# Attention on one core: two half-filled score units share a bank, 18 steps a quad in place of 20, three sets of probabilities

## The chip, the cores and the metric

One Trainium2 chip, one of its cores. The metric is the device time of one execution in microseconds (us), lower is better; of the kernel before three runs are shown, and their median counts. Beside them there is one profiled execution, of which the hardware profiler recorded every instruction and every DMA. All rows below are of that one.

## The reference, cut to what matters

The kernel computes four layers on x of 16 x 1024 x 256: a state-space layer, a feed-forward layer, an attention layer, a feed-forward layer, each on the normalised x and added to it. The change lies in the attention alone:

```python
x_proj = x @ Wqkv + bqkv
q = x_proj[:, :, :C].reshape(B, n_head, T, hd)          # 16 heads of 16, without a transpose
k = x_proj[:, :, C:2 * C].reshape(B, n_head, T, hd)
v = x_proj[:, :, 2 * C:].reshape(B, n_head, T, hd)
att = jnp.einsum('bhtd,bhsd->bhts', q, k) * (1.0 / jnp.sqrt(jnp.float32(hd)))
att = jnp.where(causal, att, jnp.float32(-jnp.inf))
att = jax.nn.softmax(att, axis=-1)
y = att @ v
y = jnp.transpose(y, (0, 2, 1, 3)).reshape(B, T, C)
return y @ Wproj + bproj
```

Since the reshape has no transpose, a head's 1024 positions are the 16 channel groups of 64 tokens: token t of a head holds positions 16 t to 16 t + 15. The scores of a head are a causal 1024 x 1024 triangle.

## The kernel before, in words

The attention is written engine by engine, in program order, with semaphores set by hand. Its main loop takes 16 batches of four **quads**, 64 in all. A quad is four heads; two of them lie on the partitions 0 to 63 (row half g = 0) and two on 64 to 127 (g = 1), and a head is named by g and by p, its column half of the stack. A matmul of one row half can run beside one of the other.

The scores are made twice. The **first pass** (`first_piece`, L1958) makes them with queries on the partitions, so that VectorE can take each row's maximum (`maxima`, L1719 and L1722). The **second pass** (`second_piece`, L1980) makes them with keys on the partitions and the maximum subtracted by a 49th row. `masked` (L1928) adds the causal mask to the diagonal blocks of a bank by two small matmuls. ScalarE's `exponentiate` (L1839) writes the probabilities of a bank to SBUF, and `times_v` (L2008) multiplies them with V into one of two halves of the result, in `o_ps`.

A **unit** is what one head has in one PSUM bank of up to 512 columns, and two tables say which key blocks and which tokens stand in it: `PASS1` (9 units a head) and `PASS2` (10 units a head, units 2 and 9 with 256 columns, the others with 512). A quad's **slot** is a walk of `STEPS` = 20 steps: step 2u + p makes unit u of the two heads of column half p, first of row half 0, then of row half 1. What TensorE does in one step for one row half is called a block here. Beside each block of the second pass stands a block of the first pass of a later quad in the other row half, by `first_pass_at`: units 4 to 17 of the next quad in steps 0 to 13, units 0 to 3 of the quad after that in the last four steps. In the 20 steps this leaves steps 14 and 15 without a first-pass block. After the first block of an odd step comes the times V of the unit before (`times_v(u)` in step 2u + 3, the last one in step 1 of the next quad's slot); after the first block of some steps comes an event (`x_events`): a projection of the next batch's queries and keys or V, the transposes of a finished half, or the output projection. Events stand at fixed step numbers and differ among the four slots of a batch.

Three PSUM banks rotate for each pass. A second-pass block waits for the exponentials of three blocks before (`second_wait`), a first-pass block for the maxima of three blocks before (`first_wait`). At steps 0 and 1 `second_wait` waits besides for `max_moved`: the quad's row maxima, which VectorE transposes after unit 8 and after unit 17 of the first pass, and which SP moves into the 49th row by eight DMAs each (`move_max`, L1417). SP's queue is in order as well; in it stand the loads of the staged queries and keys (L1397), of V (L1410), of x (L1375) and of the residual (L1424), and the stores (L1386, L1403, L1428), sorted by step numbers. GpSimd lays out the staged queries and keys (L1555) and splits projections into two parts (L1541, L1543).

There are two sets of probabilities, `probs[u % 2]`, and `exponentiate` waits until the times V of two units before is done.

Of the kernel before, what the change touches and what calls it, by code (L numbers as in the profile page):

```python
# [15 lines left out]
ACT = mybir.ActivationFunctionType  # L16
AX = mybir.AxisListType

P = 128
# [3 lines left out]
CH = 512  # L23
# [1173 lines left out]
def attention_phase(nc, sem, identf, identb, x2, x3, wqkv, bqkv, wproj, bproj, qk_scratch, v_scratch):  # L1197
# [4 lines left out]
    HD = 16  # L1202
    HT = 64
    BT = P // HD
    NBLK = HT // BT
# [9 lines left out]

    PASS1 = [[(7, 0, 32)], [(7, 32, 64)], [(6, 0, 32)], [(6, 32, 56), (0, 0, 8)], [(5, 0, 32)],
             [(5, 32, 48), (1, 0, 16)], [(4, 0, 32)], [(4, 32, 40), (2, 0, 24)], [(3, 0, 32)]]
    PASS2 = [[(0, 0, 32)], [(1, 8, 32), (3, 24, 32)], [(2, 16, 32)],
             [(0, 32, 64)], [(1, 32, 64)], [(2, 32, 64)], [(3, 32, 64)], [(4, 32, 64)],
             [(5, 40, 64), (7, 56, 64)], [(6, 48, 64)]]  # L1220
    FIRST_U2, LAST_U2 = (0, 3), (2, 9)
    UNITS1, UNITS2 = 2 * len(PASS1), len(PASS2)
    STEPS = 2 * UNITS2
    LEAD = 4
# [46 lines left out]
    with ExitStack() as ctx:  # L1271
        def sb(n, shape, dt=F32):
            return ctx.enter_context(nc.sbuf_tensor("att_" + n, shape, dt))
# [7 lines left out]
        vs = [sb(f"vs{s}", [P, CH * HD // P, 32]) for s in range(2)]  # L1281
        above = sb("above", [P, CH], BF16)
        full = [sb(f"full{k}", [P, CH]) for k in range(FULLS)]
        probs = [[sb(f"probs{k}_{i}", [P, CH]) for i in range(4)] for k in range(2)]
        o_sb = sb("o", [P, 2, CH])
        y_sb = sb("y", [P, KT, L // P, P])
        yT = [sb(f"yT{k}", [P, KT, 2 * P]) for k in range(2)]
# [74 lines left out]
        def s2_use(q, step, g):  # L1362

            return 2 * STEPS * q + 2 * step + g
# [6 lines left out]
        with nc.Block() as block:  # L1371
# [457 lines left out]
            def _(act):  # L1829
                a = nc.scalar.activation  # L1830

                def exponentiate(quad, q, step, g, old):
                    u, p = step // 2, step % 2
                    act.wait_ge(s2_full, 2 * STEPS * quad + 2 * step + g + 1)
                    if g == 0 and (old or u >= 2):
                        act.wait_ge(pv_done, UNITS2 * quad + u - 1)
                    n = sum(HD * (t1 - t0) for _, t0, t1 in PASS2[u])
                    bank = s2_ps[s2_use(q, step, g) % 3]
                    a(probs[u % 2][2 * g + p][:, 0:n], bank[:, 0:n], ACT.Exp).then_inc(exp_done, 1)  # L1839

                def project(hb, j, index):
                    bank = x_bank(index)
# [71 lines left out]
            def _(pe):  # L1914
                mm = pe.matmul

                def rows_of(stack, g, n, p, t0, t1):
                    at = NBLK * P * p
                    return stack[GROUP * g:GROUP * g + n, at + HD * t0:at + HD * t1]
# [12 lines left out]
                def diagonals(unit, end):  # L1932

                    cols, col = [], 0
                    for blk, t0, t1 in unit:
                        w = HD * (t1 - t0)
                        if (t1 == BT * (blk + 1)) if end else (t0 == BT * blk):
                            cols.append(col + w - P if end else col)
                        col += w
                    return cols  # L1940
# [21 lines left out]
                        last.then_inc(s1_full, 1)  # L1962

                def second_wait(quad, q, step, g, first):
                    use = s2_use(q, step, g)
                    if use >= 3 or not first:
                        before = 3 if use >= 3 else (1, 4, 4)[use]
                        pe.wait_ge(exp_done, 2 * STEPS * quad + 2 * step + g - before + 1)
                    if step < 2 and g == 0:
                        pe.wait_ge(max_moved[step % 2], 128 * (quad + 1))  # L1970

                def second_piece(buf, step, g, k):

                    u, p = step // 2, step % 2
                    if k >= len(PASS2[u]):
                        return
                    j, t0, t1 = PASS2[u][k]
                    bank = s2_ps[s2_use(buf, step, g) % 3]
                    col, w = sum(HD * (u1 - u0) for _, u0, u1 in PASS2[u][:k]), HD * (t1 - t0)
                    last = mm(bank[:, col:col + w], rows_of(ks[buf], g, SHIFT + 1, p, BT * j, BT * (j + 1)),  # L1980
                              rows_of(qs[buf], g, SHIFT + 1, p, t0, t1), start=k == 0,
                              stop=k == len(PASS2[u]) - 1 and not diagonals(PASS2[u], False))
                    if k == len(PASS2[u]) - 1:
# [9 lines left out]
                def times_v(quad, q, turn, u, old):  # L1993
                    s, half = q // 2, 0 if u <= LAST_U2[0] else 1
                    if u == FIRST_U2[0] and old:
                        pe.wait_ge(o_free, 2 * quad)
                    if u == FIRST_U2[1]:
                        pe.wait_ge(o_free, 2 * quad + 1)
                    pe.wait_ge(exp_done, 2 * STEPS * quad + 4 * u + 4)
                    if u == 0 and q % 2 == 0:  # L2000
                        pe.wait_ge(v_loaded[s], 16 * (turn + 1))
                    col = 0
                    for n_piece, (j, t0, t1) in enumerate(PASS2[u]):
                        w = HD * (t1 - t0)
                        for i in range(4):
                            head = 4 * (i // 2) + 2 * (q % 2) + i % 2
                            first_t = 32 * half
                            last = mm(o_ps[32 * i:32 * i + 32, HD * (t0 - first_t):HD * (t1 - first_t)],  # L2008
                                      vs[s][:, NBLK * head + j, :], probs[u % 2][i][:, col:col + w],
                                      start=(u == FIRST_U2[half]),  # L2010
                                      stop=(u == LAST_U2[half] and n_piece == len(PASS2[u]) - 1))
                        col += w
                    last.then_inc(pv_done, 1)

                def project(hb, s, j, index):
# [106 lines left out]
                pe.wait_ge(loaded, 16 * len(loads))  # L2122
                run(pe, sequence)
                times_v(4 * NB - 1, 3, NB - 1, UNITS2 - 1, True)
                pe.wait_ge(s1_free, 2 * UNITS1 * 4 * NB)
                pe.wait_ge(exp_done, 2 * STEPS * 4 * NB)
# [13 lines left out]
                for r in range(4):  # L2140
                    pe.wait_ge(yT_done, r + 1)
                    for t in range(2):
                        for f in range(KT):
                            last = mm(tail_out[r][:, t * D:(t + 1) * D], tail_yT[r][:, f, t * P:(t + 1) * P], wp[:, f, :],
                                      start=(f == 0), stop=(f == KT - 1))
# [53 lines left out]
```

## Time and profile before

| | us |
|---|---|
| median of the three runs (lowest, highest) | 3928.14 (3921.84, 3932.45) |
| span of the profiled execution | 3930.1 |
| TensorE busy | 3667.3 (93%) |
| VectorE busy | 2960.1 (75%) |
| ScalarE busy | 2237.0 (57%) |
| GpSimd busy | 1663.9 (42%) |
| main loop of the attention, first to last second-pass matmul | 1076.7 to 3301.7 |

Of the profiled execution its span is known, from the first to the last instruction. It lies within the three runs' times, 2 us above their median. Busy times are unions of the instructions' times, and matmuls overlap, so the share of TensorE says that it was hardly ever without a matmul, and not that its array was full. In the timeline rows below a start is given in us from the span's start; consecutive equal instructions are merged; an idle time before a row stands in brackets with what ended it, and where a wait is for several semaphores that name is a guess.

### The profile page before, as it was taken

To read this page: it belongs to the slowest core of one execution; us is meant where nothing else is said; L and a number is where in the kernel's file an instruction comes from. 1 tells how busy PE (TensorE), PEld (TensorE's weight loads), DVE (VectorE), ACT (ScalarE), POOL (GpSimd) and SP (SyncE) were. 2 spreads that over 40 slices of the span, in tenths; PEclk is the share of its full clock that TensorE was granted. 3 is DMA by queue.
4 is the path that set the end of the run, shared out by engine and by line. 5 is a ranking of instruction groups with operands and counts; after the bars stand their busy time and mean duration, and the time that the engine had idled before them with its cause. 6 is when DMAs were issued, how large, how long until landed. Compare 5 with 4: busy or idle time off the path is not lost. (4 is left out here: it accounts for less than half of the span.)

```text
span 3930.1 us, 77952 instructions
## 1 busy us (share of the span) xinstructions
PE 3667.3 (93%) x26062; PEld 2353.8 (60%) x26062; DVE 2960.1 (75%) x9275; ACT 2237.0 (57%) x4407; POOL 1663.9 (42%) x2027
## 2 busy tenths in 40 slices
PE   6998999998689999999999999999999997999997
PEld 5887766665445555555555555555555554666664
DVE  8998577675677788788778878878877884576675
ACT  1100565555166666666666666666666665556654
POOL 2332132333445555554555545556455520132323
PEclk9999999999699999999999999999999998999999
DMA  2333122111877776877768777687876752121211
GB/s 71 102 101 103 43 65 65 46 57 35 158 112 114 112 117 107 121 109 115 123 108 116 117 112 118 105 126 104 117 122 110 101 71 61 34 69 60 65 39 49
DMA packets 701469, 361.31 MB, mean 92 GB/s; under 512 B 305072, under 2 KB 668080, under 8 KB 701104
## 3 DMA queue, kind: packets, MB, share of 16 engines
q1 hardware_dynamic: 701104, 356.65, 50.8%
q8 instruction: 204, 3.34, 0.4%
q14 instruction: 161, 1.32, 0.2%
HBM read 204.49 MB, written 150.99 MB: 90 GB/s over the span
## 5 line engine op out<-in xcount | busy, mean ns | idle before, releaser
L1839 ACT ACTIVATE att_probs<-att_s 128x512 f32<-128x512 f32 (+1 forms) x2560 | 1319.3, 557 | 755.3 <-PE att_s L1928 430.9
L1719 DVE CUSTOM_DVE_ANT_0 att_s<-att_s,att_above 128x384 f32<-128x384 f32 (+3 forms) x2048 | 958.0, 514 | 189.0 <-PE att_s L1958 188.9
L1980 PE MATMUL att_s<-att_qs,att_ks 49*128 49x512 f32 (+3 forms) x3072 | 917.9, 388 | 90.0 <-ACT att_probs L1839 29.1
L1958 PE MATMUL att_s<-att_ks,att_qs 48*128 48x512 f32 (+3 forms) x3072 | 964.2, 407 | 5.8 <-DVE att_maxima L1722 3.7
L1980 PEld LDWEIGHTS att_s<-att_qs,att_ks 49*128 49x128 f32 x3072 | 459.7, 185 | 650.9 <-ACT att_probs L1839 433.6
L1722 DVE TENSOR_REDUCE att_maxima<-att_s 128x1 f32<-128x512 f32 x1024 | 668.8, 682 | 225.6 <-PE att_s L1958 219.3
L2008 PE MATMUL att_o_ps<-att_probs,att_vs 128*32 128x512 f32 (+3 forms) x6144 | 632.1, 499 | 0.5 <-ACT att_probs L1839 0.5
L1958 PEld LDWEIGHTS att_s<-att_ks,att_qs 48*128 48x128 f32 x3072 | 487.6, 188 | 25.1 <-DVE att_maxima L1719 8.0
L1097 PE MATMUL ffn_h2p<-ffn_h,ffn_w 128*128 128x512 f32 x768 | 363.3, 595 | 3.0 <-ACT ffn_h L968 0.9
L1928 PE MATMUL att_s<-att_mask,att_places 64*128 64x64 bf16 (+1 forms) x3072 | 332.5, 205 | 0.0
L1719 DVE DVE_READ_ACCUMULATOR2_ANT att_maxima<- 128x1 f32 x2048 | 290.0, 142 | 0.0
L946 ACT ACTIVATE ffn_uv<-ffn_uvp 128x512 f32<-128x512 f32 x256 | 153.1, 598 | 238.1 <-PE ffn_uvp L1072 238.1
L1612 POOL TENSOR_TENSOR att_x_res<-att_x_res,att_bp_row 128x512 f32<-128x512 f32 x60 | 76.2, 1285 | 420.6 <-DMA att_x_res<-x 419.7
L1555 POOL CAST att_qs<-att_staged 113x1024 fp32r<-113x1024 f32 x128 | 251.9, 1991 | 0.0
L976 ACT ACTIVATE ffn_h<-ffn_turned,ffn_b 128x512 f32<-128x512 f32 x384 | 241.9, 683 | 13.5 <-PE ffn_turned L1088 11.6
L1555 POOL CAST att_ks<-att_staged 113x1024 fp32r<-113x1024 f32 x126 | 249.4, 1992 | 0.0
L968 ACT ACTIVATE ffn_h<-ffn_h2p,ffn_b 128x512 f32<-128x512 f32 x192 | 131.9, 687 | 196.1 <-PE ffn_h2p L1097 196.1
L2008 PEld LDWEIGHTS att_o_ps<-att_probs,att_vs 128*32 128x32 f32 x6144 | 134.2, 108 | 161.1 <-issue 121.7
L1088 PEld LDWEIGHTS ffn_turned<-identf,ffn_uv 128*128 128x128 f32 x1536 | 174.5, 142 | 75.6 <-issue 53.9
L2036 PE MATMUL att_x_ps<-att_xnT,att_wqkv 128*128 128x512 f32 x714 | 198.0, 413 | 17.5 <-POOL att_xnT L1543 17.5
L158 ACT ACTIVATE ssm_xnT<-ssm_turned 128x512 fp32r<-128x512 f32 x64 | 34.9, 595 | 313.2 <-PE ssm_turned L166 313.2
L1088 PE MATMUL ffn_turned<-identf,ffn_uv 128*128 128x128 f32 x1536 | 201.6, 274 | 10.3 <-DVE ffn_uv L823 8.0
(292 smaller groups left out, 6331.1 us busy)
## 6 DMA issues: line engine op xcount, KB each, us to landing
att_staged<-qk_scratch SPq DMA_DIRECT2D x768, 128.0 KB, 7.5
qk_scratch<-att_parts SPq DMA_DIRECT2D x128, 512.0 KB, 3.7
ffn_x<-x SPq DMA_DIRECT2D x64, 512.0 KB, 5.2
ssm_x<-in_L_attn_a_x_dram SPq DMA_DIRECT2D x32, 512.0 KB, 3.8
x<-ssm_y SPq DMA_DIRECT2D x32, 512.0 KB, 3.0
x<-ffn_y SPq DMA_DIRECT2D x32, 512.0 KB, 2.9
att_x<-x SPq DMA_DIRECT2D x32, 512.0 KB, 12.3
v_scratch<-att_v_tok SPq DMA_DIRECT2D x32, 512.0 KB, 3.4
```

What stands on the lines that cost most here:

```text
L976: last = a(h1[k][:, f, :], turned_ps[:, f, :], ACT.Gelu, bias=b1[:, f:f + 1])
L1088: last = pe.transpose(turned_ps[:, f, t * P:(t + 1) * P], of[:, t, f * P:(f + 1) * P], identf[:, :])
L1097: last = mm(h2_ps[:, :], w2[:, f, :], h1[k][:, f, :], start=(f == 0), stop=(f == KT - 1))
L1555: last = g.tensor_copy(stack[0:ROWS, :].rearrange("p (t c) -> p t c", c=HD)[:, e * n:(e + 1) * n, :], staged[side][0:ROWS, :, e * n:(e + 1 ...
L1719: last = v.tensor_tensor_reduce(scores, scores, above[:, CH - w:CH], 1.0, -3.0e38, ALU.add, ALU.max, to)
L1722: last = v.tensor_reduce(to, scores, AX.X, ALU.max)
L1839: a(probs[u % 2][2 * g + p][:, 0:n], bank[:, 0:n], ACT.Exp).then_inc(exp_done, 1)
L1928: last = mm(blocks[:, at, GROUP * half:GROUP * (half + 1)], places[rows, 2 * (1 - k) + half, :], mask[rows, 1 - k, 0:len(cols), :], start= ...
L1958: last = mm(bank[:, col:col + w], rows_of(qs[buf], g, KROWS, p, BT * blk, BT * (blk + 1)), rows_of(ks[buf], g, KROWS, p, t0, t1), start=k ...
L1980: last = mm(bank[:, col:col + w], rows_of(ks[buf], g, SHIFT + 1, p, BT * j, BT * (j + 1)), rows_of(qs[buf], g, SHIFT + 1, p, t0, t1), star ...
L2008: last = mm(o_ps[32 * i:32 * i + 32, HD * (t0 - first_t):HD * (t1 - first_t)], vs[s][:, NBLK * head + j, :], probs[u % 2][i][:, col:col + ...
L2036: last = mm(bank[:, :], wq[i][:, f, cols], xnT[k][:, f, :], start=(n == 0), stop=(n == KT * len(PARTS_R) - 1))
```

## The change

`PASS2` has nine units in place of ten: the 256 columns of unit 9 (key block 6, tokens 48 to 63) become the second piece of unit 2, beside its own 256 (key block 2, tokens 16 to 31). `STEPS` follows and is 18, so that the last four steps are 14 to 17 and every step has first-pass blocks. Unit 2 belongs to the first half of the result and its new piece to the second; `TIMES_V` therefore multiplies the new piece together with unit 3, one unit later, and the bits that start an accumulation are set by the first piece of unit 3 alone. The probabilities of unit 2 live longer for that, and there are three sets, `probs[u % 3]`; `exponentiate` waits for the times V of three units before, and for unit 5, which takes the place of unit 2, for that of unit 3. With 36 blocks a quad the bank rotation comes out even and `second_wait` loses its special case. Step numbers of events, and the orders of VectorE, GpSimd and SP, stay as they are.

```diff
-    PASS2 = [[(0, 0, 32)], [(1, 8, 32), (3, 24, 32)], [(2, 16, 32)],
+    PASS2 = [[(0, 0, 32)], [(1, 8, 32), (3, 24, 32)], [(2, 16, 32), (6, 48, 64)],
              [(0, 32, 64)], [(1, 32, 64)], [(2, 32, 64)], [(3, 32, 64)], [(4, 32, 64)],
-             [(5, 40, 64), (7, 56, 64)], [(6, 48, 64)]]
-    FIRST_U2, LAST_U2 = (0, 3), (2, 9)
+             [(5, 40, 64), (7, 56, 64)]]
+    FIRST_U2, LAST_U2 = (0, 3), (2, 8)
+    TIMES_V = [[(u, n) for n in range(len(PASS2[u])) if (u, n) != (2, 1)] + ([(2, 1)] if u == 3 else [])
+               for u in range(len(PASS2))]
+    PROBS = 3
...
-        probs = [[sb(f"probs{k}_{i}", [P, CH]) for i in range(4)] for k in range(2)]
+        probs = [[sb(f"probs{k}_{i}", [P, CH]) for i in range(4)] for k in range(PROBS)]
...
-                    if g == 0 and (old or u >= 2):
-                        act.wait_ge(pv_done, UNITS2 * quad + u - 1)
+                    if g == 0 and (old or u >= PROBS):
+                        freed = u - PROBS + 1
+                        act.wait_ge(pv_done, UNITS2 * quad + (freed + 1 if u == 2 + PROBS else freed))
...
-                    use = s2_use(q, step, g)
-                    if use >= 3 or not first:
-                        before = 3 if use >= 3 else (1, 4, 4)[use]
-                        pe.wait_ge(exp_done, 2 * STEPS * quad + 2 * step + g - before + 1)
+                    if s2_use(q, step, g) >= 3 or not first:
+                        pe.wait_ge(exp_done, 2 * STEPS * quad + 2 * step + g - 2)
...
-                    for n_piece, (j, t0, t1) in enumerate(PASS2[u]):
-                        w = HD * (t1 - t0)
+                    for n_piece, (of, n) in enumerate(TIMES_V[u]):
+                        j, t0, t1 = PASS2[of][n]
+                        col, w = sum(HD * (u1 - u0) for _, u0, u1 in PASS2[of][:n]), HD * (t1 - t0)
...
-                                      vs[s][:, NBLK * head + j, :], probs[u % 2][i][:, col:col + w],
-                                      start=(u == FIRST_U2[half]),
-                                      stop=(u == LAST_U2[half] and n_piece == len(PASS2[u]) - 1))
+                                      vs[s][:, NBLK * head + j, :], probs[of % PROBS][i][:, col:col + w],
+                                      start=(u == FIRST_U2[half] and n_piece == 0),
+                                      stop=(u == LAST_U2[half] and n_piece == len(TIMES_V[u]) - 1))
```

TensorE in steps 14 and 15 of a slot, from step 14's first block to step 15's first block; a row with `att_qs,att_ks` is the second pass, with `att_ks,att_qs` the first pass, with `att_mask` the mask, and L2032 the transposes of an event. Before:

```order
L1980 MATMUL att_s_2<-att_qs,att_ks 128x512
L1928 MATMUL att_s_2<-att_mask,att_places 128x64 x2
L2032 MATMUL att_x_ps<-identf,att_x 128x128 x4
L1980 MATMUL att_s_0<-att_qs,att_ks 128x512
L1928 MATMUL att_s_0<-att_mask,att_places 128x64 x2
L1980 MATMUL att_s_1<-att_qs,att_ks 128x512
L1928 MATMUL att_s_1<-att_mask,att_places 128x64 x2
```

The same place now:

```order
L1982 MATMUL att_s_1<-att_qs,att_ks 128x512
L1932 MATMUL att_s_1<-att_mask,att_places 128x64 x2
L1962 MATMUL att_s_0<-att_ks,att_qs 128x512
L2033 MATMUL att_x_ps<-identf,att_x 128x128 x4
L1982 MATMUL att_s_2<-att_qs,att_ks 128x512
L1932 MATMUL att_s_2<-att_mask,att_places 128x64 x2
L1962 MATMUL att_s_1<-att_ks,att_qs 128x512
L1982 MATMUL att_s_0<-att_qs,att_ks 128x512
L1932 MATMUL att_s_0<-att_mask,att_places 128x64 x2
L1962 MATMUL att_s_2<-att_ks,att_qs 128x512
```

Each block of these two steps now has a first-pass block beside it, which stood two steps later before. TensorE at the end of a slot, from the second block of step 17 on, before:

```order
L1980 MATMUL att_s_0<-att_qs,att_ks 128x384
L1958 MATMUL att_s_0<-att_ks,att_qs 128x512
L1980 MATMUL att_s_0<-att_qs,att_ks 128x128
L1928 MATMUL att_s_0<-att_mask,att_places 128x2x64 x2
L1980 MATMUL att_s_1<-att_qs,att_ks 128x256
L1928 MATMUL att_s_1<-att_mask,att_places 128x64 x2
L1958 MATMUL att_s_1<-att_ks,att_qs 128x512
L1980 MATMUL att_s_2<-att_qs,att_ks 128x256
L1928 MATMUL att_s_2<-att_mask,att_places 128x64 x2
L1958 MATMUL att_s_2<-att_ks,att_qs 128x512
L1980 MATMUL att_s_0<-att_qs,att_ks 128x256
L1928 MATMUL att_s_0<-att_mask,att_places 128x64 x2
```

And now, with the next quad's step 0 right behind step 17:

```order
L1982 MATMUL att_s_2<-att_qs,att_ks 128x384
L1962 MATMUL att_s_1<-att_ks,att_qs 128x384
L1982 MATMUL att_s_2<-att_qs,att_ks 128x128
L1932 MATMUL att_s_2<-att_mask,att_places 128x2x64 x2
L1962 MATMUL att_s_1<-att_ks,att_qs 128x128
L1982 MATMUL att_s_0<-att_qs,att_ks 128x512
L1932 MATMUL att_s_0<-att_mask,att_places 128x64 x2
L1962 MATMUL att_s_2<-att_ks,att_qs 128x512
L1982 MATMUL att_s_1<-att_qs,att_ks 128x512
L1932 MATMUL att_s_1<-att_mask,att_places 128x64 x2
L1962 MATMUL att_s_0<-att_ks,att_qs 128x512
```

The three blocks of 256 columns (of four; the fourth follows after a times V) are gone, and the last unit of the first pass in a slot stands beside step 17.

## Rows read from the trace of the kernel before

**Rows 1.** Stretch: length, busy us of PE, PEld, DVE, ACT, POOL; clock, DMA
```profile
1600.00:2000.00 400.00, 383.16 (x3335) 224.65 (x3331) 320.78 (x1068) 268.60 (x541) 214.13 (x189) 1.00 0.75 112
```

**Rows 2.** Timeline of TensorE, steps 14 and 15, second slot; then fourth slot
```profile
1842.26 0.66 PE L2032 MATMUL att_x_ps<-identf,att_x 128*128 128x128 f32 x4
1842.85 0.51 PE L1980 MATMUL att_s<-att_qs,att_ks 49*128 49x512 f32 x2
...
1912.09 1.66 PE L2036 MATMUL att_x_ps<-att_xnT,att_wqkv 128*128 128x512 f32 x6
```

**Rows 3.** Timeline of TensorE, end of a second slot (start, us, what, idle before)
```profile
1845.75 0.44 PE L1980 MATMUL att_s<-att_qs,att_ks 49*128 49x384 f32 x1
...
1846.60 1.06 PE L2008 MATMUL att_o_ps<-att_probs,att_vs 128*32 128x512 f32 x8
1847.59 0.44 PE L1980 MATMUL att_s<-att_qs,att_ks 49*128 49x384 f32 x1
...
1849.04 0.35 PE L1980 MATMUL att_s<-att_qs,att_ks 49*128 49x256 f32 x1 [0.33 <-DVE att_maxima L1719]
...
1850.47 0.38 PE L1980 MATMUL att_s<-att_qs,att_ks 49*128 49x256 f32 x1
...
1852.04 0.46 PE L1980 MATMUL att_s<-att_qs,att_ks 49*128 49x512 f32 x1 [0.39 <-ACT att_probs L1839]
...
1852.51 0.64 PE L2008 MATMUL att_o_ps<-att_probs,att_vs 128*32 128x256 f32 x8
1853.08 0.50 PE L1980 MATMUL att_s<-att_qs,att_ks 49*128 49x512 f32 x1
```

**Rows 4.** Timeline of TensorE, steps 4 to 7 of the same slot
```profile
1825.56 0.38 PE L1980 MATMUL att_s<-att_qs,att_ks 49*128 49x256 f32 x1
...
1826.29 1.07 PE L2008 MATMUL att_o_ps<-att_probs,att_vs 128*32 128x384 f32 x16
...
1828.58 0.50 PE L1980 MATMUL att_s<-att_qs,att_ks 49*128 49x512 f32 x1
...
1829.28 0.64 PE L2008 MATMUL att_o_ps<-att_probs,att_vs 128*32 128x256 f32 x8
```

**Rows 5.** Timeline of VectorE: the maxima's transpose; the last read before 1852.04
```profile
1843.44 0.21 DVE L1733 STREAM_TRANSPOSE att_row_max_T<-att_row_max 128x32 f32<-128x32 f32 x1
...
1851.75 0.14 DVE L1719 DVE_READ_ACCUMULATOR2_ANT att_maxima<- 128x1 f32 x1
```

**Rows 6.** SP's timeline, same slot; and a DMA issue (KB, us to landing)
```profile
1843.69 5.41 SPq L1417 DMA_DIRECT2D att_qs<-att_row_max_T  x8
...
ssm_pre_bst<-in_L_attn_a_B_real_dram SPq DMA_DIRECT2D x1, 64.0 KB, 2.6
```

**Rows 7.** Timelines of SP and TensorE, a first slot; then a later one
```profile
1921.93 6.39 SPq L1397 DMA_DIRECT2D att_staged<-qk_scratch  x12
...
1931.78 12.10 SPq L1375 DMA_DIRECT2D att_x<-x  x1
...
1950.42 5.70 SPq L1417 DMA_DIRECT2D att_qs<-att_row_max_T  x8
...
1959.45 0.47 PE L1980 MATMUL att_s<-att_qs,att_ks 49*128 49x512 f32 x1 [0.39 <-ACT att_probs L1839]
...
2650.91 5.70 SPq L1417 DMA_DIRECT2D att_qs<-att_row_max_T  x8
...
2659.50 0.46 PE L1980 MATMUL att_s<-att_qs,att_ks 49*128 49x512 f32 x1 [0.39 <-ACT att_probs L1839]
```

**Rows 8.** Stretches as in rows 1: two falls of the clock, one long wait
```profile
3155.60:3159.00 3.40, 2.73 (x23) 1.43 (x21) 3.37 (x10) 2.76 (x6) 3.40 (x2) 1.00 1.23 122
3159.00:3162.40 3.40, 3.30 (x17) 1.06 (x16) 2.11 (x10) 1.28 (x3) 1.86 (x3) 0.54 0.12 13
...
3189.80:3203.40 13.60, 13.51 (x51) 7.00 (x50) 6.45 (x25) 5.01 (x10) 10.35 (x8) 0.51 0.70 78
...
1762.50:1766.00 3.50, 1.71 (x9) 1.05 (x6) 1.47 (x5) 1.05 (x2) 3.42 (x4) 1.00 0.05 9
```

More of the change, by code:

```diff
@@ L1834, in exponentiate @@
                     act.wait_ge(s2_full, 2 * STEPS * quad + 2 * step + g + 1)
-                    if g == 0 and (old or u >= 2):
-                        act.wait_ge(pv_done, UNITS2 * quad + u - 1)
+                    if g == 0 and (old or u >= PROBS):
+                        freed = u - PROBS + 1
+                        act.wait_ge(pv_done, UNITS2 * quad + (freed + 1 if u == 2 + PROBS else freed))
                     n = sum(HD * (t1 - t0) for _, t0, t1 in PASS2[u])
                     bank = s2_ps[s2_use(q, step, g) % 3]
-                    a(probs[u % 2][2 * g + p][:, 0:n], bank[:, 0:n], ACT.Exp).then_inc(exp_done, 1)
+                    a(probs[u % PROBS][2 * g + p][:, 0:n], bank[:, 0:n], ACT.Exp).then_inc(exp_done, 1)
                 def project(hb, j, index):
@@ L2001, in times_v @@
                         pe.wait_ge(v_loaded[s], 16 * (turn + 1))
-                    col = 0
-                    for n_piece, (j, t0, t1) in enumerate(PASS2[u]):
-                        w = HD * (t1 - t0)
+                    for n_piece, (of, n) in enumerate(TIMES_V[u]):
+                        j, t0, t1 = PASS2[of][n]
+                        col, w = sum(HD * (u1 - u0) for _, u0, u1 in PASS2[of][:n]), HD * (t1 - t0)
                         for i in range(4):
@@ L2008, in times_v @@
                             last = mm(o_ps[32 * i:32 * i + 32, HD * (t0 - first_t):HD * (t1 - first_t)],
-                                      vs[s][:, NBLK * head + j, :], probs[u % 2][i][:, col:col + w],
-                                      start=(u == FIRST_U2[half]),
-                                      stop=(u == LAST_U2[half] and n_piece == len(PASS2[u]) - 1))
-                        col += w
+                                      vs[s][:, NBLK * head + j, :], probs[of % PROBS][i][:, col:col + w],
+                                      start=(u == FIRST_U2[half] and n_piece == 0),
+                                      stop=(u == LAST_U2[half] and n_piece == len(TIMES_V[u]) - 1))
                     last.then_inc(pv_done, 1)
```

## The prediction

> **What bounds the kernel now.** I read the table of stretches first, then TensorE's timeline over one whole quad (64 quads, 20 steps each), then the queues that feed it. The loop lasts 2225 us by the table, 34.8 a quad. In a steady stretch TensorE is busy 383 of 400 us, VectorE 321, ScalarE 269 [rows 1]: TensorE sets the pace, and VectorE is the next. But busy is not full. In steps 14 and 15 the score matmuls of the second pass stand alone: two of them, in two row halves, take 0.51 us together, which is the time in which elsewhere three of four would go [rows 2, 4]. And at the end of the quad, where the second half-filled unit stands (steps 18 and 19), TensorE waits twice, 0.33 and 0.39 us [rows 3]. The first wait is for VectorE's maxima. The second is put down to ScalarE, but VectorE's last read of the block concerned ends at 1851.89, 0.15 us before TensorE goes on at 1852.04, so VectorE ends that one too [rows 3, 5].
>
> **What is removed.** I cut the quad at the starts of the blocks of the upper row half (g = 1), since these follow a break. From step 17's block (1847.59) to step 19's (1850.47) lie 2.88 us [rows 3]: two steps, with one times V in them. They go. The rest of the slot end stays, with the names of two steps earlier: before, step 19's block to the next quad's step 1 takes 1850.47 to 1852.04, 1.57 us, paced by VectorE on unit 3 of the first pass, and the same unit stands there after; then 0.47 to the times V and 0.57 for its 256 columns [rows 3]. Now that times V is the one of unit 8, with 512 columns: 0.99, as from 1846.60 to 1847.59. So 0.42 comes back. Of 40 exponentials 36 are left and 8 mask matmuls go; ScalarE is idle a third of the time [rows 1], so I put its part at nothing.
>
> **What is added in the quad.** (a) Unit 3's times V gets 256 columns more: 0.99 less 0.57, 0.42, plus a little for the change of piece, 0.45. (b) Steps 4 and 5 now hold a full bank with two masked diagonals. The stretch from step 4's second block to the times V takes 0.73 (1825.56 to 1826.29); two full blocks with double masks take 0.85 (1845.75 to 1846.60), two without masks 0.70 (1828.58 to 1829.28) [rows 3, 4]. So +0.12 there, +0.09 and +0.05 in the two stretches beside it, where only one of the two blocks grows: 0.26. (c) Steps 14 and 15 get first-pass partners. Two full blocks with single masks lie between 0.70 and 0.85, I take 0.77, against the 0.51 of the lone ones: +0.26, and +0.05 in the stretch before. If a partner in the other row half were free, this were 0; if it took its full share, 0.34. Sum added: 1.02. Net for a quad: 2.88 - 0.42 - 1.02 = 1.44, with bounds of 1.1 and 1.75; I take 1.4. 64 quads: 90 us. In the fourth slot of a batch TensorE waits over 1 us for GpSimd before the projection that follows the longer times V (the row of 1762.5 to 1766 shows TensorE busy only 1.71 of 3.5 there) [rows 8], so (a) is hidden in 15 slots: 7 more. Against this VectorE now gets four steps of maxima without the two free ones; from its 0.69 to 0.87 a block I count 0.2 of waiting in every second quad, 6 us. **Saved on TensorE: 91 us.** The third set of probabilities removes no wait: exponentials wait for scores that TensorE issues after the times V concerned, in either kernel.
>
> **What is late next.** The row maxima of the second half of the next quad are ready at 1843.65 (VectorE's transpose) and go through eight DMAs on SP's queue, 5.41 us of issuing [rows 5, 6]; TensorE needs them at step 1 of the next quad, at 1852.04 [rows 3]. This chain does not shorten, while the two steps that go lie wholly between its ends. The landing after the last issue is not shown in steady slots: at least 0, at most 1.9 (a 64 KB load lands 2.6 after issue begins, less 0.6 of issue) [rows 6]; I take 1.0. **Second slot to third:** the span is 8.39; it loses 2.88 and gains 0.33 of (c) and its neighbours, 5.84. The chain is 5.45 + 1.0 = 6.45. TensorE waits 0.6, 15 times: 9 us (bounds: 0 and 1.5 each). **First slot to second:** here SP is late. Its queue runs without a pause from the stores that follow the fourth slot's last projection (stacks issue from 1921.93), over a load that blocks it for 12.10, to the end of the eight DMAs at 1956.12; step 1 comes at 1959.45 [rows 7]. All this hangs on the fourth slot's step 16 and keeps its length. TensorE's way from that step to step 1 of the second slot loses twice 2.88 and gets back 0.42 + 1.02: 4.3 shorter, 4.1 with VectorE's waits. The room before the landing is 3.33 in this batch and 2.89 in a later one (1956.12 to 1959.45, 2656.61 to 2659.50) [rows 7], less 1.0: 2.3 and 1.9. So TensorE waits 1.8 or 2.2; I take the second, since more of the first slot's chains look like it, in 14 batches: 31 us (bounds from the landing: 0.8 and 3.1 each). The other two slots have projections of 1.66 us in steps 14 and 16, where the second slot has transposes of 0.66 [rows 2]: 2 us more room, and no wait. Behind the waiting matmul stand all of TensorE's queue, so ScalarE's and VectorE's next steps as well. **With the waits: 3930.1 - 91 + 40 = 3879.**
>
> **The clock.** In steady stretches the granted clock is 1.00. In the last batch it fell to half twice in slots with little but score blocks and times V: after 3155.6 to 3159.0, in which TensorE was busy 2.73 of 3.4 us, it ran 3.4 us at 0.54; the other time 13.6 us at 0.51. But after 1.71 of 3.5 us busy with full projections it stayed at 1.00 [rows 8]. The wait of the first slot would put some 3 us of idleness between score blocks, worse than what came before those falls. A fall costs about half its length: 1.6 (3.4 x 0.46) or 6.7 (13.6 x 0.49); I take 3.0, nearer the short one, as part of it lies in the wait itself. 14 of them: 42 us. **3879 + 42 = 3921.** The profiled span stands 2 above the median of the runs shown, so 3919 on their scale.
>
> The Trainium skill, in "TensorE: Matmul & The Clock Gate", section "A second HAM failure mode: psum-queue depth-cycling", has a kernel whose clock goes down and up again because TensorE idles briefly between groups of matmuls, and pays at each change. By that rule the clock would fall at the 0.6 us waits too. The trace agrees in the last batch (0.54, 0.51) and disagrees at 1762.5 (1.00).
>
> **The rivals.** *Clock holds:* the waits come, no falls: 3879 (3862 to 3900). For it: the clock of the steady slots did not fall, with idle stretches of 0.3 to 0.4 at each slot's end and 1.8 once. Against: the falls at 90% busy. *No waits:* the maxima land in time, because SP's chain shortens with the slot or the landing is near 0: 3839 (3825 to 3862). Against: eight issues alone take 5.4 of 5.84. *Slower, by the clock at both waits:* place, the second slot's and the third slot's step 1; price 3.0 each, 15 more falls, 45 us: 3966 (3930 to 4000). It decides against the change from 29 falls of 1.8 us on average (51 us over 3879). For it: the 0.6 us wait makes over 1 us idle with the 0.4 already there, more than the 0.66 of idleness in that 3.4 us. *VectorE takes over:* it is busy 28 of the 34.8 us of a quad, soon of 33.4 [rows 1]; if each of the four new unbroken steps waits 0.1 to 0.2 for it, 0.4 to 0.8 a quad, half of the saving that is left goes: 3879 + 38 = 3917. Against: the times V and the projections in between give it a microsecond each.
>
> The skill's "TensorEngine Tiling (Array Packing)", section "PSUM Bottleneck", warns that packing the array speeds up the matmuls but not the reading of their banks, which may become the limit; this is the last rival's rule. The trace agrees at the slot's end, where VectorE paces 1.57 us.
>
> **How the numbers follow.** Half clock after the long waits (forecast) 0.40, its own range 3895 to 3965; clock holds 0.20; no waits 0.12; clock falls at both 0.20; VectorE 0.08. What a measurement here can tell from no change is 0.3%, 12 us: 3916 to 3940. The forecast splits 0.10 / 0.18 / 0.12 into faster, same, slower; "clock holds" 0.19 / 0.01 / 0; "no waits" 0.12 / 0 / 0; "both" 0 / 0.04 / 0.16; VectorE 0.03 / 0.03 / 0.02. Sums: faster 0.44, same 0.26, slower 0.30. The range 3858 to 3970 leaves out most of "no waits", a part of "both" and little of the rest, together 0.2.
>
> **What would show it.** Between two slots the blocks of step 17 and step 1 should stand 1.57 plus the wait apart; TensorE's wait before step 1 should be released by the DMA of the row maxima, longest in the second slot, short in the third, none in the others. A quad without a wait should be 1.4 shorter; steps 14 and 15 should take 0.77. Dips of the granted clock should follow the second slot's step 1 in each batch; if there are none, the result is 3879. If SP's issue of the second maxima in the first slot starts right at the transpose, my chain there is wrong, and the result is nearer 3850. Wrong altogether would be a quad that is not shorter at all: then VectorE or the exponentials paced steps 16 to 19, and not TensorE.

## The result, and the profile after

The changed kernel is slower: 4016.29 us in the median of four runs (3990.84 to 4040.05), against 3929.52 before (3921.84 to 3932.45, four runs). The ratio is 1.0214, 95% interval 1.0187 to 1.0240. The forecast was 3919, its range ended at 3970. The profiled execution of the changed kernel has a span of 4001.6 us, 71.5 more than before. The four runs rank by the mean clock that they were granted, from 0.953 in the shortest to 0.940 in the longest.

The first thing to read is the stretch of rows 1. The columns are the same: length, busy us of PE, PEld, DVE, ACT, POOL, then the granted clock and DMA.

```profile
1600.00:2000.00 400.00, 374.25 (x3038) 219.85 (x3036) 307.40 (x1020) 250.87 (x468) 215.56 (x192) 0.94 0.72 112
```

Before, the clock of this stretch was 1.00 and TensorE busy 383 of 400 us [rows 1]. Now it is 0.94, TensorE is busy 374 of 400, and VectorE and ScalarE are less busy too. Over the whole main loop the record of the granted clock has 20 falls, together 252.6 us at half clock; before it had 2, together 17.1. Half of such a time is lost at most, since work takes twice as long in it: 126 us after, 9 before.

The second thing is what TensorE waits for in the loop: us in total, times, longest. First the kernel before, then the changed one.

```profile
PE att_s L1980 <- ACT att_probs L1839: 28.7, 74, 0.5
PE att_s L1980 <- DVE att_maxima L1722: 26.0, 38, 1.1
PE att_x_ps L2036 <- POOL att_xnT L1543: 17.5, 14, 1.8
PE att_s L1980 <- DVE att_maxima L1719: 16.6, 51, 0.3
...
PE att_s L1980 <- DMA att_qs<-att_row_max_T: 0.7, 1, 0.7
```

```profile
PE att_x_ps L2037 <- POOL att_xnT L1546: 36.7, 14, 4.1
PE att_s L1982 <- DMA att_qs<-att_row_max_T: 33.6, 19, 3.3
PE att_s L1982 <- DVE att_maxima L1725: 29.7, 40, 1.5
```

Two waits are new or longer. The row maxima, which came in time in all slots but one, now stop TensorE 19 times; and the wait for GpSimd before the third projection of the fourth slot has doubled. The change has not only removed two steps of work, it has taken 2.9 us from under every chain that runs through the end of a slot.

A place where it does all of this is the end of a first slot. TensorE's timeline (start, us, what, idle before):

```profile
1995.73 0.44 PE L1982 MATMUL att_s<-att_qs,att_ks 49*128 49x384 f32 x1
...
1999.41 0.76 PE L1982 MATMUL att_s<-att_qs,att_ks 49*128 49x512 f32 x1 [2.24 <-DMA att_qs<-att_row_max_T]
...
2000.24 1.93 PE L2010 MATMUL att_o_ps<-att_probs,att_vs 128*32 128x384 f32 x16
```

From step 17's second block to step 1 of the next quad there are 3.68 us, where 1.72 are enough (the fifth experiment below). The scores and the times V behind it take 1.7 and 1.8 times as long: 0.76 for a matmul that took 0.46, 1.93 for the times V that took 1.07 [rows 3, 4]. The stretches around it say why; the fall begins at 1998.9, within the wait, and lasts 27.3 us:

```profile
1995.24:1998.65 3.41, 1.94 (x22) 1.05 (x14) 3.20 (x11) 1.96 (x4) 3.30 (x3) 1.00 0.02 4
1998.65:2025.96 27.31, 26.55 (x153) 14.37 (x153) 14.08 (x46) 11.67 (x22) 13.04 (x11) 0.50 0.67 88
2025.96:2029.40 3.44, 3.44 (x23) 2.09 (x21) 2.05 (x10) 1.67 (x4) 0.00 (x0) 0.97 0.00 0
```

SP's timeline shows why the maxima were late: the load of x blocks its queue for 10 us, then come eight DMAs for the first maxima, two stores, and only then the eight for the second, whose transpose was done at 1990.06 on VectorE (its row first).

```profile
1989.85 0.21 DVE L1736 STREAM_TRANSPOSE att_row_max_T<-att_row_max 128x32 f32<-128x32 f32 x1
...
1975.29 10.04 SPq L1378 DMA_DIRECT2D att_x<-x  x1
1985.37 6.15 SPq L1420 DMA_DIRECT2D att_qs<-att_row_max_T  x8
...
1992.60 5.71 SPq L1420 DMA_DIRECT2D att_qs<-att_row_max_T  x8
```

The falls stand in few places:

| where a fall begins | falls | us at half clock | where it ends |
|---|---|---|---|
| second slot, step 0 or 1 | 7 | 150.2 | step 10 (five), 6, 2 |
| third slot, step 0 or 1 | 4 | 27.3 | step 4 (two), 2 (two) |
| fourth slot, step 10 | 7 | 30.7 | step 10 or 11 |
| elsewhere (the last batch) | 2 | 44.4 | |

The longest fall, 41.0 us, is in the last row. It stands in the fourth slot of the last batch, where TensorE has no projection at all, behind a wait that puts the blocks of steps 17 and 1 1.2 us further apart than usual.

Set against the kernel before, the sum closes roughly. Quads without a fall, compared slot by slot, take 34.8, 31.4, 35.5 and 34.9 us in the median where before they took 35.5, 32.2, 36.8 and 35.3: 3.1 a batch less, 47 to 50 in all, waits included. The falls add up to 118 at most. The main loop is 66.9 us longer (2225.0 by the table ahead, 2291.9 now) and what lies around it 4.6. The quads without a fall are no fair sample, though: in the second slots the blocks of steps 17 and 1 stand 2.3 us apart on average where no fall follows and 3.8 where one does, so the 47 to 50 leave out the longest waits.

### The profile page after: what moved, and what is told of

The parts are those of the page before. It is cut to its first block and busy times, and to the rows that moved or that the text cites. A ratio compares the mean times of both kernels' runs of the same rounds, so it can differ in the third digit from the quotient of the medians.

```text
span 4001.6 us, 76542 instructions
## 1 busy us (share of the span) xinstructions
PE 3698.8 (92%) x25550; PEld 2376.0 (59%) x25550; DVE 2974.0 (74%) x9275; ACT 2208.5 (55%) x4151; POOL 1661.2 (42%) x2027
## 5 line engine op out<-in xcount | busy, mean ns | idle before, releaser
L1843 ACT ACTIVATE att_probs<-att_s 128x512 f32<-128x512 f32 x2304 | 1291.1, 599 | 851.1 <-PE att_s L1932 467.3
L1962 PE MATMUL att_s<-att_ks,att_qs 48*128 48x512 f32 (+3 forms) x3072 | 1017.6, 417 | 7.2 <-DVE att_maxima L1725 3.7
L1982 PEld LDWEIGHTS att_s<-att_qs,att_ks 49*128 49x128 f32 x3072 | 487.0, 195 | 623.9 <-ACT att_probs L1843 413.5
L2010 PE MATMUL att_o_ps<-att_probs,att_vs 128*32 128x512 f32 (+3 forms) x6144 | 654.4, 523 | 0.7 <-ACT att_probs L1843 0.7
L1962 PEld LDWEIGHTS att_s<-att_ks,att_qs 48*128 48x128 f32 x3072 | 502.6, 196 | 25.3 <-DVE att_maxima L1722 7.9
L1932 PE MATMUL att_s<-att_mask,att_places 64*128 64x128 bf16 (+1 forms) x2560 | 341.0, 219 | 0.0
L2010 PEld LDWEIGHTS att_o_ps<-att_probs,att_vs 128*32 128x32 f32 x6144 | 145.6, 112 | 219.5 <-issue 165.2
L2037 PE MATMUL att_x_ps<-att_xnT,att_wqkv 128*128 128x512 f32 x714 | 205.8, 425 | 36.7 <-POOL att_xnT L1546 36.7
L823 DVE SCALAR_TENSOR_TENSOR ffn_uv<-ffn_uv,ffn_c_pos 128x256 f32<-128x256 f32 x512 | 208.4, 479 | 2.3
```

Of the source, the lines that this page charges most:

```text
L823: last = v.scalar_tensor_tensor(out=new[:, t, 0:D], in0=old[:, t, D:2 * D], scalar=c_pos[i][j][:, t, k:k + 1], in1=old[:, t, 0:D], op0=ALU ...
L1843: a(probs[u % PROBS][2 * g + p][:, 0:n], bank[:, 0:n], ACT.Exp).then_inc(exp_done, 1)
L1932: last = mm(blocks[:, at, GROUP * half:GROUP * (half + 1)], places[rows, 2 * (1 - k) + half, :], mask[rows, 1 - k, 0:len(cols), :], start= ...
L1962: last = mm(bank[:, col:col + w], rows_of(qs[buf], g, KROWS, p, BT * blk, BT * (blk + 1)), rows_of(ks[buf], g, KROWS, p, t0, t1), start=k ...
```

## The experiments

Theory A: the 18 steps do save what the sum said; TensorE's new stops lower the granted clock, and that costs more than the saving. Rivals: B, the new walk itself lowers the clock (other matmuls in other places); C, the waits can't be removed by order alone. Each kernel has beside it the median of the kernel before that was timed with it; where these medians differ, as between two chips, the ratio is the fairer measure.

| kernel | median us (range) | before beside it | ratio (95%) | falls in the loop: number, us |
|---|---|---|---|---|
| changed kernel | 4016.29 (3990.84 to 4040.05) | 3929.52 | 1.0214 (1.0187 to 1.0240) | 20, 253 |
| before, row maxima held back | 4088.83 (4076.34 to 4098.15) | 3930.77 | 1.0389 (1.0354 to 1.0423) | 26, 311 |
| changed, matmuls in the wait | 3931.91 (3916.63 to 3939.56) | 3930.77 | 0.9999 (0.9983 to 1.0015) | 14, 65 |
| changed, first pass six ahead | 3901.65 (3890.14 to 3916.33) | 3930.77 | 0.9924 (0.9896 to 0.9952) | 12, 72 |
| the same, GpSimd's layout later | 3857.34 (3853.06 to 3866.91) | 3930.77 | 0.9816 (0.9790 to 0.9843) | 3, 14 |
| the same, store of V later | 3839.35 (3834.83 to 3847.08) | 3916.40 | 0.9799 (0.9774 to 0.9824) | 1, 3 |
| changed, GpSimd's layout later only | 3945.14 (3933.16 to 3964.81) | 3916.40 | 1.0090 (1.0054 to 1.0125) | 18, 164 |
| changed, full matmuls behind the wait | 4018.55 (one run) | 3916.40 | | 29, 195 |
| before, three sets of probabilities | 3918.21 (3916.28 to 3929.98) | 3916.40 | 1.0004 (0.9992 to 1.0017) | 6, 31 |

### The kernel before, with the wait alone

```diff
+    DELAY_TO = 16
...
                     sp.wait_ge(row_max_turned, 2 * quad + p + 1)
+                    if p == 1 and buf in (1, 2) and quad > 0:
+                        sp.wait_ge(s2_full, 2 * STEPS * (quad - 1) + 2 * DELAY_TO + 2)
```

> The kernel before with nothing changed but that SP, in the first and second slot of a batch, starts the move of the second row maxima only when TensorE has made the scores of step 16. By 5.4 us of issuing and 1.7 us to the landing TensorE then waits 1.0 to 1.5 us at the next slot's step 1, 29 times in all: 29 to 44 us of waiting. Theory A (the wait itself lowers the clock): falls at the starts of the second and third slots, as in the changed kernel (14 there, 6 us of cost each), though the walk is the old one: 30 to 90 us more, together 4000 to 4070. Rival B (the falls belong to the new walk): waits alone, the granted clock holds at 0.98 for the whole run: 3958 to 3975.

This gives the kernel before, with all its 20 steps, the new wait and nothing else. TensorE's waits in it, and one wait with the stretches around the fall that follows:

```profile
PE att_s L1983 <- DMA att_qs<-att_row_max_T: 43.1, 31, 2.5
```

```profile
1726.38 0.47 PE L1983 MATMUL att_s<-att_qs,att_ks 49*128 49x512 f32 x1 [1.35 <-DMA att_qs<-att_row_max_T]
```

```profile
1724.20:1727.60 3.40, 2.05 (x28) 1.41 (x24) 2.61 (x9) 2.07 (x4) 0.29 (x1) 1.00 0.38 118
1727.60:1748.10 20.50, 20.50 (x115) 11.00 (x115) 12.88 (x43) 9.95 (x20) 10.48 (x8) 0.50 0.88 97
```

The waits add up to 43 us, some 10 of which stood there before under VectorE's and ScalarE's names: the blocks of the two steps stand 33 us further apart in sum. 26 falls come, 12 in the second slot and 11 in the third. The time is 158 us up. Theory A holds and was even too small; rival B falls, since the old walk shows the same. The wait is the same almost everywhere here: in 14 of the 16 second slots 2.49 to 2.52 us lie between the blocks, where 1.56 lay before. Behind 11 of these 14 the clock fell, behind three it held.

### The changed kernel, with work in the wait

```diff
+                    if step == 1 and g == 0 and q in (1, 2):
+                        for _ in range(6 if q == 1 else 4):
+                            mm(s2_ps[s2_use(q, step, g) % 3][:, :], wq[0][:, 0, 0:P], wq[0][:, 0, 0:CH], start=True, stop=True)
                     if step < 2 and g == 0:
                         pe.wait_ge(max_moved[step % 2], 128 * (quad + 1))
```

> The changed kernel, with six matmuls of 128 rows and 512 columns at the second slot's step 1 and four at the third's, ahead of the wait for the row maxima, into the bank that the step's own scores then overwrite: TensorE waits for the same maxima, but works meanwhile. Theory A (idleness of TensorE in the wait lowers the clock): the same step takes as long or up to 1 us longer, the falls of the second and third slots go, those of the fourth (6) stay: 3900 to 3930. Rival B (the clock falls whatever stands in the wait, or falls for what comes after it): the falls stay, 4010 to 4050. Rival D (a wait only delays, and the falls come from less full matmuls in the slot that follows): the first fall comes later in the slot instead of going: 3950 to 4010.

A second slot's step 1, with the added matmuls in place of the idle time:

```profile
2377.52 1.63 PE L1973 MATMUL att_s<-att_wqkv 128*128 128x512 f32 x6
2379.08 0.50 PE L1985 MATMUL att_s<-att_qs,att_ks 49*128 49x512 f32 x1
```

TensorE goes on no earlier (2.95 us between the blocks here, 3.2 in the median, 2.7 without the added work), and yet the kernel is 84 us faster, though still 2 above the range of theory A. The falls of the second and third slots went from 11 with 177 us to 4 with 24; those of the fourth slot are still there, 9 with 38. So it is the idleness in the wait, and not the wait's length in time or what follows alone, that lowers the clock. The added matmuls are full ones, over all 128 rows; whether small ones would do was not run.

### The waits removed: first pass further ahead, SP's order

```diff
-    LEAD = 4
+    LEAD = 6
...
-                        tasks += [(6, lambda: move_max(4 * b + q + 1, (q + 1) % 4, 0)),
-                                  (15, lambda: move_max(4 * b + q + 1, (q + 1) % 4, 1))]
+                        tasks += [(4, lambda: move_max(4 * b + q + 1, (q + 1) % 4, 0)),
+                                  (13, lambda: move_max(4 * b + q + 1, (q + 1) % 4, 1))]
...
-                            tasks += [(3, lambda: load_v(2 * b + 1, 1))]
+                            tasks += [(15.5, lambda: load_v(2 * b + 1, 1))]
```

> The changed kernel, with the first pass two units further ahead (six instead of four), so that the second row maxima of the next quad are turned at step 11 and not at 13, their move two steps earlier in SP's queue, and in the first slot the load of V behind that move. Theory A (the clock falls because TensorE stands still for the row maxima at step 1): these waits (33.6 us in 19) go, the falls in the second and third slots go with them, those at step 10 of the fourth slot (6 falls, about 14 us of cost) and GpSimd's wait there (36.7 us) stay. Of 126 us of cost in the loop about 20 stay: 3870 to 3900. Rival B (the clock falls because the walk of 18 steps as such gives TensorE fewer pauses or other matmuls, whatever it waits for): the waits go, the falls stay: 3970 to 4000. Rival C (SP cannot be early enough, a load blocks the queue anyway): the wait of the second slot stays near 1 us, and with it the falls there: 3960 to 3990.

The third slot's wait is gone (the maxima land 2.1 us or more ahead), and so are its falls at step 1. In the first slot the maxima are turned two steps earlier, but SP starts their move 5 us after the transpose: its queue stands at the store of V, which is waiting for GpSimd. There rival C is right, though the wait that is left is small: 8.4 us in 8 for the row maxima, three falls in the second slot with 24 us in place of 150. The fourth slot keeps its wait (32.4 us) and six falls. The time came out 2 us above the upper end of A.

### GpSimd's layout behind the split

```diff
-                                tasks += [(LAY_OUT_AT[PIECES * side + e],
+                                tasks += [((9.3, 10.2, 12.2, 14.2)[PIECES * side + e] if q == 3 else LAY_OUT_AT[PIECES * side + e],
```

> The changed kernel with GpSimd's layout of the staged queries and keys in the fourth slot behind the split of the second transposed half; nothing else. Theory A (the wait there grew because the layout waits for a load that hangs on the slot before, and the split stands behind it): TensorE's wait for GpSimd before step 10 goes from 36.7 us to under 10, the 8 falls at that place go (about 17 us of cost), the falls at the starts of the second and third slots stay: 3955 to 3985. Rival (the falls at step 10 come with the projections themselves or with the end of the merged times V): they stay, and only the wait goes: 3985 to 4005.

> As the run with the first pass six units ahead, and in the fourth slot of a batch GpSimd lays out the staged queries and keys after it has split the second transposed half, not before. Theory A: no wait of TensorE for GpSimd before step 10 of the fourth slot (36.7 us in all, longest 4.1, now under 5) and no fall of the clock there: 3835 to 3860, the time that the sum of TensorE's work alone gave. Rival B (the 18 steps as such lower the clock): falls stay, over 3950. If the layout is now late for the first pass two slots later, a new wait shows at step 12 of a slot, and the time is above the run without this edit.

The wait it is aimed at, in the changed kernel: GpSimd's timeline first, TensorE's below it.

```profile
2089.52 0.18 POOL L1556 TENSOR_TENSOR att_pool_carrier<-att_eps 1x1 f32<-1x1 f32 x1 [1.24 <-DMA att_staged<-qk_scratch]
2089.66 3.96 POOL L1558 CAST att_qs<-att_staged 113x1024 fp32r<-113x1024 f32 x2
2093.57 0.60 POOL L1544 CAST att_xnT<-att_full 128x512 fp32r<-128x512 f32 x1
2094.25 1.26 POOL L1546 TENSOR_TENSOR att_xnT<-att_full,att_xnT 128x512 fp32r<-128x512 f32 x1
```

```profile
2095.66 1.61 PE L2037 MATMUL att_x_ps<-att_xnT,att_wqkv 128*128 128x512 f32 x6 [2.05 <-POOL att_xnT L1546]
```

GpSimd waits for the stacks that SP loads at the slot's start, lays out the queries for 4 us, and only then splits what TensorE waits for. That load hangs on the store of V of the slot before, so this chain, too, runs through the shortened slot end. With the layout behind the split, in the changed kernel alone, TensorE's wait for GpSimd went from 36.7 to 9.3 us, and of the seven falls at step 10 none was left. (The expectation counts eight of them and another six; the recorded clock of the changed kernel has seven falls there.) The waits for the row maxima did not stay as they were: they grew from 33.6 to 44.6 us, with 15 falls and 150 us at the starts of the second and third slots, where the changed kernel had 11 and 177. The time lies 10 us under the range of theory A, on a chip where the kernel before is 13 us faster; by the ratios the edit is worth 1.2%. Added to the kernel above, it took 44 us off: 3857.

### All waits removed

```diff
-                            tasks += [(10, lambda: store_v(2 * b + 2, 0, b + 1))]
+                            tasks += [(15, lambda: store_v(2 * b + 2, 0, b + 1))]
```

> As the run with the first pass six units ahead and GpSimd's layout after the split (3857), and in the first slot the store of V also behind the move of the second row maxima; in that run SP stood from 2319 to 2330 before this store, and the move of the maxima, turned about 5 us earlier, behind it. Theory A: the move starts at the transpose, as in the other slots; the last waits of TensorE for the row maxima (6.8 us in 7) and the two falls at the second slot's start (10.2 us at half clock) go: 3843 to 3855. Rival: the next thing in the second slot is late instead, VectorE's maxima (55 us of waits in 100 in that run) or GpSimd's layouts, and the time stays at 3853 to 3862.

The move now starts at the transpose also in the first slot (SP, below), and the end of the slot shows no wait for the maxima (TensorE): 1.71 us from step 17's block to step 1, of which VectorE's last 0.27 are all that is idle.

```profile
2321.64 5.40 SPq L1420 DMA_DIRECT2D att_qs<-att_row_max_T  x8
2327.09 0.44 SPq L1431 DMA_DIRECT2D x<-att_x_res  x1
2327.93 0.37 SPq L1406 DMA_DIRECT2D v_scratch<-att_v_tok  x1
```

```profile
2331.75 0.44 PE L1982 MATMUL att_s<-att_qs,att_ks 49*128 49x384 f32 x1
...
2333.46 0.46 PE L1982 MATMUL att_s<-att_qs,att_ks 49*128 49x512 f32 x1 [0.27 <-DVE att_maxima L1722]
```

The stretch of rows 1, and what TensorE still waits for:

```profile
1600.00:2000.00 400.00, 387.22 (x3316) 227.68 (x3318) 333.87 (x1110) 272.67 (x511) 230.65 (x204) 1.00 0.78 119
```

```profile
PE att_s L1982 <- DVE att_maxima L1722: 29.3, 69, 0.5
PE att_s L1982 <- DVE att_maxima L1725: 28.0, 38, 1.0
PE att_x_ps L2037 <- POOL att_xnT L1546: 7.5, 14, 0.5
```

One fall of 3.4 us is left in the loop. The kernel beats both: 2.0% under the one before, 4.1% under the changed one by the two ratios. The time, 3839, is 4 us under the range of theory A, on a chip where the kernel before is 14 us faster than beside the kernels above. From the kernel without this last edit the ratios do not tell it apart (0.9799 and 0.9816, intervals that overlap), so what the edit does is shown by the waits and falls and not by the time. The change was worth making, and the orders around it had to move with it. What these orders alone would give the kernel before was not run; of the 77 us between the two, up to 10 are GpSimd's shorter wait (17.5 to 7.5 us), which the later layout might give there too.

### What ends a fall

```diff
+                    if step == 4 and g == 0 and q == 1:
+                        for _ in range(8):
+                            mm(s2_ps[s2_use(q, step, g) % 3][:, :], wq[0][:, 0, 0:P], wq[0][:, 0, 0:CH], start=True, stop=True)
```

> The changed kernel with eight matmuls of 128 rows and 512 columns at the second slot's step 4, some 7 us behind the wait for the row maxima, into a bank that the scores then overwrite. In the changed kernel the falls that begin at the second slot's step 0 or 1 last until step 10 (23.9 or 27.3 us; five of seven), where the output projection stands, those of the third slot until step 4, where a projection stands, those at the fourth slot's step 10 one or two grains. Theory A (a fall lasts until TensorE gets matmuls that fill its array): the falls of the second slot now end at step 4 to 6, at 7 to 14 us each; the eight cost 2 us a slot at full clock, 30 us in all, so the time is 3990 to 4020. Rival (the length of a fall is chance, or hangs on the wait before it): falls of over 20 us are still there, 4020 to 4060.

One fall with the added matmuls at its end, as TensorE's row and as stretches:

```profile
2150.57 3.76 PE L1973 MATMUL att_s<-att_wqkv 128*128 128x512 f32 x8
2154.26 0.38 PE L1985 MATMUL att_s<-att_qs,att_ks 49*128 49x256 f32 x1
```

```profile
2140.20:2153.90 13.70, 12.94 (x68) 7.72 (x68) 5.23 (x20) 3.85 (x7) 6.68 (x6) 0.51 1.16 161
2153.90:2157.30 3.40, 3.40 (x39) 1.95 (x37) 1.97 (x7) 1.83 (x4) 2.25 (x4) 0.96 0.51 52
```

Of 13 falls that begin in the second slot none goes past step 4. Six were over before the added matmuls; the seven that met them ended 2.8 to 4.0 us after the first of the eight began, within 0.6 us of the end of the last. In the three kernels with the wait and without these matmuls (changed, changed with GpSimd's layout later, before with the maxima held back) 20 of 29 such falls went past it, ten of them to step 10, where the output projection stands. So eight such matmuls in a row do end a fall. What ends one without them is open: nine of the 29 ended by step 4, three of the ten at step 10 ended up to 0.3 us before the output projection began, and the ten had come through at least three groups of 128x128 transposes, which use all 128 rows too. As a remedy it is worth nothing: the eight cost 2 us in every second slot, and the time stayed where it was (4018.55, one run).

### Three sets of probabilities alone

```diff
-                        act.wait_ge(pv_done, UNITS2 * quad + u - 1)
+                        act.wait_ge(pv_done, UNITS2 * quad + u - 2)
...
-                    a(probs[u % 2][2 * g + p][:, 0:n], bank[:, 0:n], ACT.Exp).then_inc(exp_done, 1)
+                    a(probs[(UNITS2 * quad + u) % 3][2 * g + p][:, 0:n], bank[:, 0:n], ACT.Exp).then_inc(exp_done, 1)
```

> The kernel before with three sets of probabilities in place of two and nothing else: the walk of 20 steps, its waits and the row maxima as they are. Theory A (the third set takes away no wait, since an exponential waits for scores that TensorE issues after the times V concerned): 3929, within 6. Rival (TensorE's 69 waits put down to ScalarE, 26.9 us, are waits for a free set): 3900 to 3912.

No difference, 1.0004 (0.9992 to 1.0017), and the waits put down to ScalarE are as before. The third set is needed by the change and gains nothing itself.

## Why the prediction went wrong, step by step

**The saving on TensorE, 91 us: right in kind, some 20 too large.** With all waits removed, the median quads of the four slots take 34.3, 31.2, 35.7 and 33.6 us, 4.9 a batch less than before: 79 in 16 batches. Of these 10 are GpSimd's shorter wait, which the later layout gave; the terms of the sum are left with 69, or 1.1 a quad, the lower of its bounds. About half of the gap is the slot end: I kept 1.57 us from step 17 to step 1 from the old rows; it is 1.72, 10 us over 64 quads. VectorE ends the wait there too, and now has four such steps in a row; that this is the reason was not tested. Unit 3's times V grew by 0.43 (0.45 forecast), steps 4 and 5 take 0.85 as forecast. Steps 14 and 15 take more than 0.77, by the slots' medians 0.81 to 0.89; here 0.88:

```profile
2035.34 0.49 PE L1982 MATMUL att_s<-att_qs,att_ks 49*128 49x512 f32 x1
...
2036.22 1.06 PE L2010 MATMUL att_o_ps<-att_probs,att_vs 128*32 128x512 f32 x8
```

**The waits for the row maxima, 40 us: right in place and reason, 7 too large.** They came in the two slots where the sum put them. Between the blocks of step 17 and step 1 there is a mean of 1.2 us too much in the second slot (0 to 3.0; forecast 2.2) and 0.9 in the third (mostly 0.5; forecast 0.6): 33 us. The landing comes 1.0 us after the end of the last issue in the median, as I took it. What I had wrong is that SP's chain in the first slot keeps its length: the load of x blocks the queue for 10.4 us in the median, 11.8 before.

**"Hidden in 15 slots: 7 more": wrong.** In the fourth slot I let the wait for GpSimd absorb the longer times V. It grew instead, from 17.5 to 36.7 us, and brought seven falls. The chain behind it (store of V, stacks, layout, split) starts before the slot end that was shortened, exactly as the maxima's does; I traced the second and not the first.

**The clock, 42 us: the step that failed; the term was too small by a factor of two to three.** Outside the clock the sum had 51 us of saving. Quads without a fall give 47 to 50, without the longest waits; the parts one by one (69 saved, 33 and 19 of longer waits for the maxima and for GpSimd) give 17. So 3879 for a clock that holds was near, but partly by luck, and between 84 and 118 us are left for the falls beyond those of before. I put 14 falls at 3.0 us, all behind the second slot's wait. Seven came there, at up to 10.7 us each (half of 21.5): up to 75 us in place of 42. The other 13, with up to 51 us, lie where the forecast had none: four in the third slot, seven in the fourth, two in the last batch. I had the two lengths, 3.4 and 13.6 us, in my rows and took a price near the short one; the rows said nothing of what ends a fall. Here a fall in the second slot lasted 17 to 27 us in six of seven cases, with score blocks, times V and transposes as all that TensorE has there until step 10. A reading was wrong as well: "the falls at 90% busy" had TensorE busy 2.73 of 3.40 us ahead of the first of them, 80% [rows 8]. The rival that named the clock at both waits had the sign and the two places, and its upper end, 4000, was 16 us under the median. Its reason did not hold: behind the ten waits of about 0.5 us in the third slot no fall came, and the four that came there stood behind waits of 0.8 to 1.9.

By the rule in the Trainium skill ("TensorE: Matmul & The Clock Gate", section "A second HAM failure mode: psum-queue depth-cycling") brief pauses between groups of matmuls suffice to bring the clock down and up. I had set against it a stop of 1.8 us at which the clock held [rows 8]. The trace now agrees with the page where the blocks of steps 17 and 1 stand 0.8 us or more further apart than without a wait: 11 falls behind 17 such waits of the second and third slots, none behind the other 15. That with the wait alone, in the kernel before, the same wait left the clock as it was in 3 of 14 slots is also there, and is not explained by the page or by a run here.

## What to carry to other kernels

Before shortening a loop, list every chain that passes through the stretch to be cut (a load behind a store, a move behind a reduction) and not only the one that ends at its last wait; each loses the same time, and the orders that feed it have to move with the change. And price a stop of TensorE by the work that follows it: in front of a long run of small matmuls a stop of 1 us cost up to 13 (half of a 27 us fall), and six useless matmuls in it, or an earlier start of the chain, took most of that away.

## What the runs showed of the hardware that was not expected

- A stop beyond the usual 0.4 us, of 0.9 to 1.0 in 26 of 32 slots (0.6 to 2.1 in the others) and with no other edit, lowered the granted clock to half (1.2 GHz) behind 23 of the 32 in the kernel before; the stretch ahead of such a fall shows TensorE busy 2.05 of 3.40 us.
- At half clock TensorE can be busy all the time (20.50 of 20.50 us in one fall) and the clock stays down for up to 27 us in a stretch of score blocks, times V and transposes, for 41 in the last batch's fourth slot. Eight full matmuls in a row ended all seven falls that met them.
- SP's queue blocks at what follows the load of V, which goes in 8192 pieces of 64 bytes: 10 to 12 us at a load of x behind it. With the load of V put later the same load of x issues in 0.44 us:

```profile
2315.88 0.44 SPq L1378 DMA_DIRECT2D att_x<-x  x1
```
